# A one-hot adjacency built in PSUM: ScalarE empties and clears four banks per instruction instead of two

## The chip, the cores and the metric

The kernel runs on one core of one Trainium2 chip. The metric is the device time of one execution, in microseconds (us). Three runs of the kernel before gave 4199.42, 4205.75 and 4206.56 us, a median of 4205.75 us.

## The reference

The reference is two graph layers on 6250 nodes with 128 features and 206,250 edges (`src`, `dst`; the edges are ordered by destination and include one loop per node). The first layer is a typed attention layer. The second, which this change touches, sums over neighbours:

```python
agg = jax.ops.segment_sum(x[src], dst, num_segments=N)
h = (1.0 + eps) * x + agg
h = jax.nn.relu(_batchnorm(h @ W1 + b1, g1, be1))
h = jax.nn.relu(_batchnorm(h @ W2 + b2, g2, be2))
return h + x            # and a layer norm of x + this
```

## The kernel before

The kernel computes `agg` as a dense product. Eight consecutive destination nodes are a **window** (`WIN` = 8). For every window it builds a count matrix: how often each of the 6272 (padded) source nodes is the source of an edge into each of the eight nodes. A source is split into a low digit (0 to 127, the partition) and a high digit (0 to 48), so a window's counts are 128 partitions x `WC` = 49 * 8 = 392 columns, one PSUM bank. There are `NV` = 896 windows with the padding, and eight banks, `bank[w % 8]` for window w.

**Steps.** The 128 edges of one tile that fall into one window are one step. VectorE makes two one-hot matrices: `low_hot8` (line 1849, one instruction for eight steps) and `pair_hot` (line 1853, one instruction per step, 128x392). TensorE adds their product to the window's bank (line 1200, `start=False`). There are 2400 steps in 300 rounds of eight. Counted from the inputs, 2393 of them are real; they fill 884 windows, 2.71 steps each. `ARING` = 32 one-hots are kept, so VectorE may run 32 steps ahead of TensorE (line 1848 waits for the round four before).

**Emptying a bank.** ScalarE copies finished banks as f16 into `adj_stage`, then writes zeros over them (`copy` with scale 0, all through line 693). Eight windows are one unit; there are two stages, and the SyncE queue stores each unit to HBM (`adj_d`, line 554).

**The semaphores.** SyncE waits until TensorE has done the last step of a pair of windows (`finished_i` holds the step) and raises `windows_done` by one per pair (line 550). ScalarE waits for it, copies, waits for `windows_copied`, zeroes, and raises `windows_taken`. GpSimd's queue waits for `windows_taken` before it raises `has_room` (line 685), once for each **group of four steps**, with the number that the group's last step needs: window w needs `windows_taken` of at least w // 2 + 1 (`room_i`). TensorE waits for `has_room` and `pairs_hot` (line 1198 and 1199) at every fourth step. Both SyncE and GpSimd load their thresholds into registers as they go, eight at a time (the helper at line 386). SyncE's order for one unit is: signal the first pair of the next unit, wait for this unit's `windows_taken`, store it, signal the next unit's other three pairs.

**After the stage.** VectorE splits x into three bf16 parts (lines 1862 to 1865), SyncE loads the matrix of 56 windows at a time (line 575), and TensorE multiplies (line 1215).

Of the kernel before, what the change touches and what calls it, by code (L numbers as in the profile page):

```python
# [24 lines left out]
P = 128  # L25
# [50 lines left out]
def gnn_kernel(nc, x, src, dst, edge_type, node_type, Wk, bk, Wq, bq, Wv, bv, Wa, ba, rel_pri, rel_att,  # L76
# [22 lines left out]
    WC = NB * WIN  # L99
# [31 lines left out]
    with ExitStack() as ctx:  # L131
# [5 lines left out]
        def sem(name):  # L137
            if name not in sems:
                sems[name] = ctx.enter_context(nc.semaphore(name))
            return sems[name]  # L140

        psum = ctx.enter_context(nc.psum_tensor("psum", [P, 8 * 512], F32))[:, :]
# [130 lines left out]
        def hot_step_bf16(par, t):  # L273
# [69 lines left out]
                    for u in range(ARING // STRIDE)]  # L343
# [3 lines left out]
        iota_w = arena[:, A1:A1 + WC // 2].bitcast(F16)  # L347
# [6 lines left out]
        adj_stage = [work[:, ARING * P // 2 + u * STRIDE * WC // 2:ARING * P // 2 + (u + 1) * STRIDE * WC // 2].bitcast(F16)  # L354
                     for u in range(2)]
# [334 lines left out]
        def _(act):  # L690

            def copy(to, of, **kw):
                return act.activation(to, of, ACT.Copy, **kw)  # L693
# [160 lines left out]
                for j, to in enumerate((win_key, low_key)):  # L854
                    copy(to[:, b * 512:b * 512 + n], bank[2 * (b % 2) + j][:, 0:n]).then_inc(sem("keys_copied"), 1)

            def two_banks(j):
                return psum[:, 1024 * j:1024 * j + 1024].rearrange("p (w c) -> p w c", c=512)[:, :, 0:WC]

            def zero_banks(j):  # L860
                copy(two_banks(j), iota_w.unsqueeze(1).to_broadcast([P, 2, WC]), scale=0.0).then_inc(sem("windows_taken"), 1)

            act.wait_ge(sem("keys_copied"), 2 * -(-AG // 4))
            for j in range(4):
                zero_banks(j)
            with act.Fori(0, NV // (2 * STRIDE)) as i:
                for u in range(2):
                    act.wait_ge(sem(f"adj_stored{u}"), 16 * i + 1)
                    for j in range(4):
                        act.wait_ge(sem("windows_done"), (2 * i + u) * 4 + j + 1)  # L870
                        copy(adj_stage[u][:, 2 * j * WC:(2 * j + 2) * WC].rearrange("p (w c) -> p w c", c=WC),
                             two_banks(j)).then_inc(sem("windows_copied"), 1)
                        act.wait_ge(sem("windows_copied"), (2 * i + u) * 4 + j + 1)
                        zero_banks(j)

            act.wait_ge(sem("x1_split"), NB // EC)
# [3 lines left out]
            for m, y in ((0, y1), (1, y2)):  # L880
# [7 lines left out]
                for lo, hi in CH:  # L888
                    act.activation(y[:, lo:hi], y[:, lo:hi], ACT.Relu, bias=stat[:, 3:4],
                                   scale=stat[:, 2:3]).then_inc(sem("relu_done"), 1)  # L890
# [1067 lines left out]
```

## Time and profile before

| | |
|---|---|
| median of three runs | 4205.75 us |
| the profiled execution's own time | 4193.92 us |
| its span (first to last instruction) | 4192.1 us |
| mean granted TensorE clock | 0.858 |
| first and last step of the counting stage on TensorE | 2828.59 and 3612.73 us |

The span is what lies between the first and the last instruction of the profiled execution. Times inside it are counted from its start. Busy shares over the whole span mix stages with different limits, so the counting stage, about 2824 to 3622 us, is read by itself. An instruction's row gives its start and its length; in square brackets stands how long its engine had been idle before it and what ended that.

### The profile page before, as it was taken

The numbers are of one execution on the slowest core, as the hardware profiler recorded it, in microseconds if no ns is written. First come the engines' busy times: TensorE is split into PE (matmuls) and PEld (weight loads), VectorE is DVE, ScalarE is ACT, GpSimd is POOL, SyncE is SP. The second block draws the span as 40 slices with busy tenths as digits, with TensorE's granted clock in tenths as the row PEclk, the third lists the DMA queues.
The fourth block names the chain that finished last, engine by engine and source line by source line (L and its number), as shares of the span: only waits on it lengthen the run. The fifth ranks groups of instructions, "written<-read, shape, count | busy, mean of one in ns | idle before, by whom it ended". The sixth has DMA issues, their size and how long they took to land.

```text
span 4192.1 us, 88403 instructions
## 1 busy us (share of the span) xinstructions
PE 3209.4 (77%) x21793; PEld 2205.5 (53%) x21794; DVE 3059.2 (73%) x10669; ACT 1255.4 (30%) x1913; POOL 1773.6 (42%) x1814
## 2 busy tenths in 40 slices
PE   5987888788788888888888844866666666599993
PEld 4764655556556566556655534754434444355551
DVE  3568887777777777777777775779999999733335
ACT  3640111111111111111111110229888988500005
POOL 3026777777777777777777752310000000000000
PEclk9998898888888888887788866559999999899996
DMA  5343333333333333343333400002222222454431
GB/s 149 122 163 89 112 112 112 111 112 112 112 112 112 113 111 112 112 113 112 111 113 111 126 22 4 0 0 107 115 115 107 115 115 115 176 215 202 189 148 31
DMA packets 169363, 465.48 MB, mean 111 GB/s; under 512 B 57023, under 2 KB 90281, under 8 KB 167032
## 3 DMA queue, kind: packets, MB, share of 16 engines
q0 software_dynamic: 82336, 223.26, 18.8%
q1 hardware_dynamic: 80722, 236.06, 14.7%
q10 hardware_dynamic: 6080, 4.19, 0.5%
q14 instruction: 209, 1.71, 0.1%
q8 instruction: 16, 0.26, 0.0%
HBM read 335.70 MB, written 130.13 MB: 111 GB/s over the span
## 4 chain that ended last, share of the span: by engine, by line
PE 27%; POOL 27%; DVE 23%; issue 14%; DMA 3%; DVEq 2%; ACT 2%; ACTq 1%; SPq 1%; POOLq 0%
POOL arena L619 27%; PE psum L1215 11%; DVE arena L1853 11%; PE psum L1200 3%; DVE work L1849 3%; PE psum L956 2%; PE psum L1072 2%; PE psum L1161 2%; PE psum L1024 1%; DVE work L1544 1%; DVE acc L1569 1%; DVEq L381 1%; PE psum L960 1%; PE psum L1154 1%; PE psum L1163 1%
## 5 line engine op out<-in xcount | busy, mean ns | idle before, releaser
L619 POOL DMA_INDIRECT arena<-kvtab,work x1664 | 1592.6, 957 | 728.4 <-issue 504.4
L693 ACT ACTIVATE work<-psum 128x784 f16<-128x784 f32 (+4 forms) x972 | 702.4, 738 | 509.2 <-PE psum L1013 323.5
L1024 PE MATMUL psum<-Qsplit,work 128*128 x5028 | 682.0, 251 | 139.2 <-DVE work L1584 75.8
L1072 PE MATMUL psum<-work 128*128 128x136 f32 x3360 | 716.3, 347 | 46.2 <-DVE acc L1569 30.1
L1200 PE MATMUL psum<-arena,work 128*128 128x392 f16 x2400 | 514.0, 346 | 276.5 <-DVE arena L1853 188.8
L1024 PEld LDWEIGHTS psum<-Qsplit,work 128*128 128x128 bf16 x5028 | 498.1, 100 | 328.7 <-issue 192.3
L1072 PEld LDWEIGHTS psum<-work 128*128 128x128 f32 x3360 | 551.8, 230 | 154.2 <-DVE acc L1569 119.4
L1853 DVE TENSOR_SCALAR arena<-arena,keyslot 128x392 f16<-128x392 f16 x2400 | 580.0, 314 | 0.0
L1200 PEld LDWEIGHTS psum<-arena,work 128*128 128x128 f16 x2400 | 319.8, 144 | 470.4 <-issue 451.9
L1569 DVE TENSOR_TENSOR acc<-psum,acc 128x136 f32 x1680 | 485.0, 289 | 107.1 <-PE psum L1072 62.7
L1584 DVE TENSOR_TENSOR work<-arena,psum 128x512 f32<-128x512 f32 x416 | 275.7, 680 | 332.6 <-DMA arena<-kvtab,work 303.9
L803 ACT ACTIVATE psum<-psum 128x128 f32<-128x128 f32 x104 | 27.2, 262 | 1539.7 <-PE psum L1096 1539.7
L1544 DVE TENSOR_SCALAR work<-iota_f,work 128x128 f32<-128x128 f32 x1680 | 383.2, 305 | 5.7 <-PE psum L1072 3.4
L1879 DVE TENSOR_TENSOR acc<-psum,acc 128x8 f32 x896 | 148.9, 166 | 321.9 <-PE psum L1215 138.1
L693 ACT ACTIVATE psum<-arena 128x784 f32<-128x784 f16 x452 | 374.3, 829 | 14.2
L1590 DVE TENSOR_REDUCE work<-work 128x32 f32<-128x512 f32 x416 | 272.4, 675 | 0.0
L1646 DVE TENSOR_TENSOR work<-arena,psum 128x512 f32<-128x512 f32 x416 | 271.9, 673 | 0.0
L1013 PE MATMUL psum<-identb,work 128*128 128x128 bf16 x1680 | 131.1, 221 | 168.9 <-DVE work L1544 167.5
L1215 PE MATMUL psum<-work,Qsplit 128*128 128x448 f16 x1176 | 225.8, 355 | 29.0 <-DMA work<-adj_d 29.0
L1215 PE MATMUL psum<-arena,Qsplit 128*128 128x448 f16 x1176 | 223.8, 352 | 0.0
L1076 PE MATMUL psum<-work 128*32 128x145 f32 x3360 | 219.9, 340 | 0.0
L1849 DVE TENSOR_TENSOR work<-arena 128x1024 f16<-128x1024 f16 x300 | 205.4, 685 | 18.8 <-PE psum L1200 17.5
(329 smaller groups left out, 2694.5 us busy)
## 6 DMA issues: line engine op xcount, KB each, us to landing
adj_d<-work SPq DMA_DIRECT2D x112, 784.0 KB, 3.3
work<-adj_d SPq DMA_DIRECT2D x8, 5488.0 KB, 16.1
arena<-adj_d SPq DMA_DIRECT2D x8, 5488.0 KB, 15.7
arena<-kvtab,work POOLq DMA_INDIRECT x1664
kvtab<-work SPq DMA_DIRECT2D x49, 512.0 KB, 2.6
list_d<-work SPq DMA_DIRECT2D x420, 4.5 KB
work<-reset_d SPq DMA_DIRECT2D x104, 64.0 KB
work<-rec_d SPq DMA_DIRECT2D x105, 56.0 KB
```

The costliest lines, as they stand in the source:

```text
L619: return pool.indirect_dma_start(to, None, table, bass.IndirectOffsetOnAxis(ap=idx, axis=0))
L693: return act.activation(to, of, ACT.Copy, **kw)
L1024: last = mm(bank[Q_BANK[q]][:, j * P:(j + 1) * P], hotT[:, t * P:(t + 1) * P], Qsplit[:, bass.ds(regs[t] * (3 * P) + part * P, P)], start= ...
L1072: mm(bank[5 + t % RING // 2][:, t % 2 * 256:t % 2 * 256 + SUMW], hot_step((u + 1) % 2, t), rows3[:, t, 0:SUMW], start=True, stop=True).the ...
L1200: mm(psum[:, bass.ds(regs[j], WC)], low_hot8[u][:, :, j], pair_hot[u * STRIDE + j], start=False, stop=True, skip_group_check=True).then_in ...
L1215: last = mm(o, x1s[:, (hi * 3 + part_) * P:(hi * 3 + part_ + 1) * P], a3[:, :, hi * WIN:(hi + 1) * WIN], start=(hi == 0 and part_ == 0), s ...
L1544: last = v.tensor_scalar(hot_step(par, t), iota_f, key[:, t:t + 1], None, ALU.is_equal)
L1569: v.tensor_tensor(a, bank[5 + t % RING // 2][:, t % 2 * 256:t % 2 * 256 + SUMW], a, ALU.add).then_inc(sem("acc_done"), 1)
L1584: v.tensor_tensor(pr[q % 2].rearrange("e (t c) -> e t c", c=P), kv3[:, 4 * q:4 * q + 4, 0:P], bank[Q_BANK[q]].rearrange("e (t c) -> e t c" ...
L1590: v.tensor_reduce(att[:, q * 32:q * 32 + 32], pr[q % 2].rearrange("e (a d) -> e a d", d=DK), AX.X, ALU.add).then_inc(sem("att_made"), 1)
L1849: v.tensor_tensor(low_hot8[u], iota_l8, low_key[:, bass.ds(k * STRIDE, STRIDE)].unsqueeze(1) .to_broadcast([P, P, STRIDE]), ALU.is_equal)
L1853: last = v.tensor_scalar(pair_hot[q], iota_w, keyslot[:, q:q + 1], None, ALU.is_equal)
```

## The change

`two_banks(j)` (1024 columns of PSUM, two windows) becomes `four_banks(j)` (2048 columns, four windows). The two initial passes, the copies and the zeroings are issued half as often, each on four banks; `windows_taken` rises by two per zeroing, so that the thresholds of SyncE and GpSimd stay valid; ScalarE waits for the last pair of the four. Neither TensorE's, VectorE's, GpSimd's nor SyncE's program changes.

```diff
-            def two_banks(j):
-                return psum[:, 1024 * j:1024 * j + 1024].rearrange("p (w c) -> p w c", c=512)[:, :, 0:WC]
+            def four_banks(j):
+                return psum[:, 2048 * j:2048 * j + 2048].rearrange("p (w c) -> p w c", c=512)[:, :, 0:WC]
 
             def zero_banks(j):
-                copy(two_banks(j), iota_w.unsqueeze(1).to_broadcast([P, 2, WC]), scale=0.0).then_inc(sem("windows_taken"), 1)
+                copy(four_banks(j), iota_w.unsqueeze(1).to_broadcast([P, 4, WC]), scale=0.0).then_inc(sem("windows_taken"), 2)
 
             act.wait_ge(sem("keys_copied"), 2 * -(-AG // 4))
-            for j in range(4):
+            for j in range(2):
                 zero_banks(j)
             with act.Fori(0, NV // (2 * STRIDE)) as i:
                 for u in range(2):
                     act.wait_ge(sem(f"adj_stored{u}"), 16 * i + 1)
-                    for j in range(4):
-                        act.wait_ge(sem("windows_done"), (2 * i + u) * 4 + j + 1)
-                        copy(adj_stage[u][:, 2 * j * WC:(2 * j + 2) * WC].rearrange("p (w c) -> p w c", c=WC),
-                             two_banks(j)).then_inc(sem("windows_copied"), 1)
-                        act.wait_ge(sem("windows_copied"), (2 * i + u) * 4 + j + 1)
+                    for j in range(2):
+                        act.wait_ge(sem("windows_done"), (2 * i + u) * 4 + 2 * j + 2)
+                        copy(adj_stage[u][:, 4 * j * WC:(4 * j + 4) * WC].rearrange("p (w c) -> p w c", c=WC),
+                             four_banks(j)).then_inc(sem("windows_copied"), 1)
+                        act.wait_ge(sem("windows_copied"), (2 * i + u) * 2 + j + 1)
                         zero_banks(j)
```

The program order on ScalarE, at the head of the loop over units (`work<-psum` is the copy into `adj_stage`, `psum<-arena` the zeroing). Before, the first unit:

```order
L693 ACTIVATE psum<-arena 128x2x392 x4
L866 UNCONDITIONAL_BRANCH
L866 ISA
L870 ISA
L693 ACTIVATE work<-psum 128x784
L693 ACTIVATE psum<-arena 128x2x392
L870 REGISTER_ALU
L693 ACTIVATE work<-psum 128x784
L693 ACTIVATE psum<-arena 128x2x392
```

And after, at the same place:

```order
L693 ACTIVATE psum<-arena 128x4x392 x2
L866 UNCONDITIONAL_BRANCH
L866 ISA
L870 ISA
L693 ACTIVATE work<-psum 128x1568
L873 ISA
L693 ACTIVATE psum<-arena 128x4x392
L870 REGISTER_ALU
L693 ACTIVATE work<-psum 128x1568
L873 REGISTER_ALU
L693 ACTIVATE psum<-arena 128x4x392
```

Each unit now has two copies and two zeroings instead of four and four, and a register instruction for the wait of line 873 stands between a copy and its zeroing.

## Rows read from the trace of the kernel before

**Rows 1.** The page: busy time of the engines, share of the span, instructions.

```profile
PE 3209.4 (77%) x21793; PEld 2205.5 (53%) x21794; DVE 3059.2 (73%) x10669; ACT 1255.4 (30%) x1913; POOL 1773.6 (42%) x1814
```

**Rows 2.** One stretch: busy us of PE, PEld, DVE, ACT, POOL; clock; DMA.

```profile
2850.00:3600.00 750.00, 490.58 (x2296) 305.03 (x2295) 721.81 (x2649) 671.85 (x847) 0.00 (x0) 0.99 0.28 113
```

**Rows 3.** TensorE's group of 2850 to 3600: busy us, mean ns, idle before, releasers.

```profile
L1200 PE MATMUL psum<-arena,work 128*128 128x392 f16 x2296 | 490.9, 345 | 259.9 <-DVE arena L1853 184.4 <-POOLq L685 67.1 <-issue 1.4
```

**Rows 4.** Chain of waits by line, 2850 to 3600.

```profile
by line: DVE arena L1853 57.6%; DVE work L1849 16.5%; PE psum L1200 15.8%; issue 6.2%; ACT work L693 1.2%; DVEq L1849 1.2%; DVEq L1842 0.5%; ACT psum L693 0.5%; POOLq L386 0.3%; SPq L386 0.2%; POOLq L682 0.0%; SPq L559 0.0%; POOLq L685 0.0%
```

**Rows 5.** Timeline: one turn of the ring (32 steps) on VectorE.

```profile
3001.72 0.18 DVE L1845 COPY keyslot<-arena 128x32 f32 x1
...
3012.20 0.18 DVE L1845 COPY keyslot<-arena 128x32 f32 x1
```

**Rows 6.** ScalarE's groups of the whole program, by form.

```profile
L693 ACT ACTIVATE psum<-arena 128x784 f32<-128x784 f16 x452 | 374.3, 829 | 14.2
L693 ACT ACTIVATE work<-psum 128x784 f16<-128x784 f32 x448 | 362.9, 810 | 70.6 <-SPq L550 69.9
...
L693 ACT ACTIVATE work<-psum 128x512 f32<-128x512 f32 x111 | 60.2, 588 | 16.0 <-DMA rec_d<-work 10.0 <-PE psum L1000 3.9 <-SPq L455 1.6
```

**Rows 7.** Timeline: ScalarE back to back.

```profile
2999.72 0.81 ACT L693 ACTIVATE work<-psum 128x784 f16<-128x784 f32 x1
...
3000.55 0.83 ACT L693 ACTIVATE psum<-arena 128x784 f32<-128x784 f16 x1
3001.32 0.81 ACT L693 ACTIVATE work<-psum 128x784 f16<-128x784 f32 x1
```

**Rows 8.** Timeline: a zeroing, and TensorE released by GpSimd's queue; two places.

```profile
3008.47 0.83 ACT L693 ACTIVATE psum<-arena 128x784 f32<-128x784 f16 x1
...
3009.53 1.55 PE L1200 MATMUL psum<-arena,work 128*128 128x392 f16 x8 [1.36 <-POOLq L685]
3011.54 1.55 PE L1200 MATMUL psum<-arena,work 128*128 128x392 f16 x8 [0.46 <-DVE arena L1853]
...
3139.09 0.83 ACT L693 ACTIVATE psum<-arena 128x784 f32<-128x784 f16 x1
...
3140.07 1.31 PE L1200 MATMUL psum<-arena,work 128*128 128x392 f16 x5 [1.31 <-POOLq L685]
```

**Rows 9.** Timeline: TensorE starts a group, and ScalarE is released by SyncE; two places.

```profile
3051.46 1.22 PE L1200 MATMUL psum<-arena,work 128*128 128x392 f16 x6 [1.39 <-DVE arena L1853]
3051.91 0.82 ACT L693 ACTIVATE work<-psum 128x784 f16<-128x784 f32 x1 [0.49 <-SPq L550]
...
3087.70 0.88 PE L1200 MATMUL psum<-arena,work 128*128 128x392 f16 x4 [1.31 <-DVE arena L1853]
3088.32 0.82 ACT L693 ACTIVATE work<-psum 128x784 f16<-128x784 f32 x1 [0.26 <-SPq L550]
```

**Rows 10.** GpSimd's queue, line 386, 2900 to 3500: ns min/median/max.

```profile
L386 POOLq FUSED_REGOPS  x456: 147/147/153, 2907.2 to 3495.5; - x152
...
L386 POOLq TENSOR_LOAD <-arena x57: 562/567/1052, 2906.6 to 3493.3; - x57
```

**Rows 11.** Timeline: the stage's start.

```profile
2828.59 7.91 PE L1200 MATMUL psum<-arena,work 128*128 128x392 f16 x32 [6.35 <-POOLq L685]
...
2830.84 0.82 ACT L693 ACTIVATE work<-psum 128x784 f16<-128x784 f32 x1 [4.59 <-SPq L550]
```

**Rows 12.** Timeline: the stage's end, and what follows.

```profile
3611.43 1.30 PE L1200 MATMUL psum<-arena,work 128*128 128x392 f16 x4 [1.95 <-POOLq L685]
...
3621.53 0.83 ACT L693 ACTIVATE psum<-arena 128x784 f32<-128x784 f16 x1
...
3622.38 0.34 SPq L554 DMA_DIRECT2D adj_d<-work  x1
...
3625.71 0.34 SPq L575 DMA_DIRECT2D work<-adj_d  x1
...
3639.68 0.34 SPq L575 DMA_DIRECT2D arena<-adj_d  x1
...
3641.73 0.53 PE L1215 MATMUL psum<-work,Qsplit 128*128 128x448 f16 x1 [29.00 <-DMA work<-adj_d]
```

## The prediction

> **What bounds the kernel now.** I read the page first: VectorE (DVE) is busy for 73% of the span and ScalarE (ACT) for 30% [rows 1], which says little, because the change sits in one stage. The busy times by stretch come next. From 2850 to 3600 us VectorE is busy 721.8 of 750 us (96%), ScalarE 671.9 (90%), TensorE (PE) 490.6 (65%), at a granted clock of 0.99 of full speed, the 2.4 GHz level [rows 2]. So VectorE sets the pace and ScalarE is the runner-up with little to spare. The groups agree: TensorE idles 184 us for VectorE's one-hots, but 67 us for GpSimd's `has_room`, so a full bank is already sometimes the last thing it waits for [rows 3]. The chain of waits runs mostly over VectorE's one-hots (57.6% and 16.5%), with 15.8% over TensorE [rows 4].
>
> The paces, per half of the banks (four windows). The inputs give 2393 steps in 884 windows, 10.83 steps per half, 221 halves. VectorE makes 32 steps in 3012.20 - 3001.72 = 10.48 us [rows 5], 0.3275 us each: **3.55 us per half**. ScalarE back to back needs 0.83 from copy to zeroing and 0.77 from zeroing to copy [rows 7], twice per half: 3.20 us. Before the change the two are nearly independent: when TensorE fills one pair of banks, up to three others are being emptied, and the ring of 32 one-hots hides the rest.
>
> **What the change removes.** 448 instructions of ScalarE. Its copies cost 588 ns at 512 columns and 810 ns at 784 [rows 6], a slope of 0.816 ns per column. A copy of 1568 columns is then 0.810 + 784 x 0.816 ns = 1.45 us and a zeroing 0.829 + 0.64 = 1.47 us. Back to back: 1.45 + 0.02 (the wait for the copy, 0.83 - 0.81 [rows 7]) + 1.47 - 0.06 (0.83 - 0.77, their overlap) = 2.88 us per half, 0.32 less than before, 71 us over 221 halves. It is worth nothing by itself, since VectorE's 3.55 covers it.
>
> The Trainium skill ("ScalarE: Activation LUTs", section "What ACT_TABLE_LOAD costs") gives such an ACTIVATE as 186 ns + 0.833 ns per element. That makes 839 ns at 784 where the rows have 810 and 829, so they are a little under it [rows 6]; by the rule both long instructions would be 1.49 us, 0.06 us more per half than I take, some 13 us over the stage.
>
> **What it adds: a handover that closes on itself.** TensorE asks for room by groups of four steps, with the need of the group's last step. Where a group holds the end of half h+1 and the start of half h+2, its first steps too wait until half h is copied and zeroed. But then ScalarE, done with h, has nothing: h+1 is finished only by that very group. Before, the same group held up one pair while ScalarE had two finished pairs to go on with. So now ScalarE idles for the whole way round, which is:
> - end of the zeroing to TensorE's start, through GpSimd: 3140.07 - (3139.09 + 0.83) = 0.15 and 3009.53 - (3008.47 + 0.83) = 0.23 [rows 8]; I take the middle, 0.19;
> - TensorE's start to ScalarE's start, through SyncE: 3051.91 - 3051.46 = 0.45 where the first step of the group ended the window, 3088.32 - 3087.70 = 0.62 where it was the second [rows 9]; so 0.46, and 0.165 more per further step.
>
> By the inputs, of 221 halves 55, 59 and 48 end on the first, second and third step of a group, 162 in all, and 59 on the fourth, where nothing is shared. The mean position adds (59 + 2 x 48)/162 x 0.165 = 0.16. The idle time is 0.19 + 0.46 + 0.16 = **0.81 us**, and such a half takes 1.45 + 0.02 + 1.47 + 0.81 = 3.75 us. Where nothing is shared, a second half of a unit takes 2.88. A first half must wait for SyncE, which is queued on this unit's zeroing, issues the store (0.34) and only then signals the pair: 3622.38 - (3621.53 + 0.83) = 0.02 to the issue [rows 12], 0.34, and some 0.1 for the signal, 0.46 beyond 2.94, so 3.40. Mean 3.14. (In a shared half this wait of SyncE runs beside the 0.81 and costs nothing.) Together (162 x 3.75 + 59 x 3.14)/221 = **3.59 us per half** on the loop of ScalarE, against VectorE's 3.55. The runner-up becomes the bound, by a hair.
>
> **Its cover.** Within the loop TensorE must also do the rest of the half, eight steps per 3011.54 - 3009.53 = 2.01 us [rows 8]: 0.19 + 1.0 + 2.0 = 3.2 of 3.75 us, hidden. But GpSimd's queue loads eight thresholds every eight groups: 562 ns + 8 x 147 ns = 1.74 us [rows 10]. If that falls just behind the shared group (75 loads, one position in 2.7, so 28 times), TensorE's next group starts 0.19 us after the load instead of 1.0 us after the shared one began, at 1.9 instead of 1.2: 0.7 late, 0.2 more than the slack of 0.55. With the longer halves (up to 13 steps, counted from the inputs) it may be 0.6: 28 x 0.2 to 28 x 0.6 = 6 to 17 us. I take 8.
>
> **The sum.** Before, the first copy starts at 2830.84 [rows 11] and the last zeroing ends at 3622.36 [rows 12]. After, the first copy waits for four windows instead of two: TensorE starts at 2828.59 and does its first 32 steps in 7.91 us [rows 11], so 11 steps take 2.7 to 3.6 us, and the copy starts near 2832.3. Then 220 x 3.59 = 790 us to the last real half, 4 x 2.94 = 12 us for it and three empty ones, and 8 for the threshold loads: 2832.3 + 790 + 12 + 8 = 3642, which is 20 us later than 3622.36. What follows moves with it: the store's landing, the load at 3625.71 and the product at 3641.73 hang on the last zeroing [rows 12]. The second load of the matrix, at 3639.68 in the profile before, would be issued while the first still runs; if they shared the bandwidth the first would lose up to 8 us, and if they are served in order nothing; I take nothing. VectorE's splits end before the load, as they do now.
>
> So +20 us: 4214 from the profiled execution's own 4193.92, and 4226 from the median of 4205.75, which lies 12 us above that execution. **I predict 4226 us.**
>
> Bounds. The way round at its shortest, all on the low rows (0.15, 0.45) and no loads exposed: 3.59 - 0.04 = 3.55, which is VectorE's pace, and the stage ends at 2832 + 220 x 3.55 + 12 = 3625, +3. Below VectorE's pace it can't go, so a gain has only the ends: in the tail ScalarE runs through empty windows at 2.88 instead of 3.20 per half, 1 us. At the longest: a hop of 0.23 instead of 0.19 (162 x 0.04 = 6), the loads at 17 (+9), instructions 0.06 longer in each half (+13): 28 on 20, near +48.
>
> **Rivals.**
> - *VectorE keeps the pace (not slower).* If the way round is nearer 0.7 than 0.8 us, or if the ring of 32 steps absorbs it, the stage stays at VectorE's 96% and only the ends move, by -1 to +3: 4207 us. For it: the gap between the two paces is 0.04 us. Against it: 162 of 221 halves are shared, and the loop has no slack of its own. It decides below an idle time of 0.75 us. To this belongs the hope that fewer, larger instructions pay: the Trainium skill ("Perfetto Trace Analysis", section "Optimizing Scalar/DVE Operations") says that grouping can improve throughput if the engine is saturated. ScalarE at 90% with VectorE at 96% is not the saturated one here [rows 2], so by the rows its freed 71 us are not spent.
> - *The loads of thresholds lie in the loop.* If each of the 75 loads of GpSimd holds TensorE for 1.1 us beyond the group it has, that is 83 us instead of 8, and 4300 us. For it: the 67 us that TensorE already waits for line 685 [rows 3]. Against it: the load may run while ScalarE empties a half.
> - *The change frees ScalarE and something gains (faster).* Shorter instruction lists let ScalarE answer earlier, TensorE's 67 us of room waits shrink, and VectorE's last 4% of idle time closes: at best 10 us, 4196 us. Nothing in the rows shows VectorE waiting for room.
>
> **How the numbers follow.** The forecast 0.5, VectorE's pace 0.28, loads in the loop or a longer way round (+50 and more) 0.15, faster 0.07. A change under 0.2% (8 us) can't be told from none in this kernel. The forecast's own spread lies a fifth below 8 us, VectorE's pace almost all within it: slower 0.4 + 0.02 + 0.15 + a little, same the rest. Slower 0.6, same 0.32, faster 0.08. The range, 4198 to 4280, leaves out half of the rival of the loads and the best of the gains.
>
> **What would show it.** In the profile after, ScalarE's copies at 1.45 and zeroings at 1.47 us; ScalarE's idle time before copies in the stage up from 64 us to some 120 or more, with SyncE's line 550 as releaser and most waits near 0.8 us; TensorE's idle time for line 685 well above 67 us; VectorE's busy share down to 94% or less, waiting for TensorE at line 1849. If VectorE stays at 96%, the loop's price was too high. If ScalarE's copies wait 1.5 us and more, the GpSimd or SyncE queues are in the loop. If the clock of the stage falls from 0.99, the cause is another one.

## The result: 2.6% slower, and the profile after

The changed kernel takes 4315.16 us (median of 4 runs, 4308.78 to 4322.06) against 4206.16 us for the kernel before on the same chip: ratio 1.0262, 95% interval 1.024 to 1.0284. The forecast was 4226 us, 20 us more than before, with a range up to 4280. The direction was right, the size was missed by a factor of more than five, and the time lies outside the range.

All of it is in the counting stage. Its length is best taken from SyncE's first store of a unit to its last, since what lies ahead of the stage shifts by some 20 us from execution to execution. The rows are the store's line in the two profiles, with the starts of the first and the last of 112. Before:

```profile
L554 SPq DMA_DIRECT2D adj_d<-work x112: 332/335/389, 2838.2 to 3622.4; - x112
```

After:

```profile
L554 SPq DMA_DIRECT2D adj_d<-work x112: 332/335/390, 2838.2 to 3739.8; - x112
```

That is 784.2 us before and 901.6 us after, 117 us more. The busy times of 2850 to 3600 us after answer to [rows 2]:

```profile
2850.00:3600.00 750.00, 473.87 (x2005) 282.58 (x2004) 640.88 (x2325) 546.80 (x370) 0.00 (x0) 0.88 0.24 98
```

VectorE fell from 721.8 to 640.9 us busy (96% to 85%) and ScalarE from 671.9 to 546.8 (90% to 73%). Both have room, so neither is the bound by its work. TensorE did 2005 steps in this window instead of 2296, and its granted clock fell from 0.99 to 0.88. Next, the groups of the same window:

```profile
L1200 PE MATMUL psum<-arena,work 128*128 128x392 f16 x2005 | 474.1, 386 | 274.8 <-POOLq L685 160.4 <-DVE arena L1853 70.0 <-issue 43.6
L693 ACT ACTIVATE psum<-arena 128x1568 f32<-128x1568 f16 x185 | 274.3, 1483 | 16.9
L693 ACT ACTIVATE work<-psum 128x1568 f16<-128x1568 f32 x185 | 273.1, 1476 | 186.7 <-SPq L550 186.5
L1849 DVE TENSOR_TENSOR work<-arena 128x1024 f16<-128x1024 f16 x251 | 172.8, 689 | 100.2 <-PE psum L1200 91.9 <-DVE keyslot L1845 6.8
```

ScalarE waits 186.5 us for SyncE's signal (64.0 before), TensorE 160.4 us for room (67.1 in [rows 3]), VectorE 91.9 us for TensorE (17.0). The mean of a step on TensorE is 386 ns instead of 345. And the chain of waits has changed its owner, against [rows 4]:

```profile
by line: PE psum L1200 26.9%; ACT work L693 16.8%; ACT psum L693 16.3%; DVE arena L1853 15.4%; issue 13.0%; POOLq L386 5.3%; DVE work L1849 3.3%; POOLq L685 0.6%; SPq L386 0.5%; POOLq L682 0.4%; SPq L554 0.3%; DVEq L1849 0.3%; DVEq L1842 0.
```

VectorE's two lines have gone from 74% of it to 19%; the copy, the clearing and TensorE's steps make 60%, GpSimd's loads of thresholds 5.3%.

One turn of the way round, in the timeline of after:

```profile
3011.63 1.48 ACT L693 ACTIVATE psum<-arena 128x1568 f32<-128x1568 f16 x1
...
3013.38 0.88 PE L1200 MATMUL psum<-arena,work 128*128 128x392 f16 x4 [1.21 <-POOLq L685]
3013.84 1.48 ACT L693 ACTIVATE work<-psum 128x1568 f16<-128x1568 f32 x1 [0.73 <-SPq L550]
...
3015.41 1.48 ACT L693 ACTIVATE psum<-arena 128x1568 f32<-128x1568 f16 x1
```

The clearing ends at 3013.11, TensorE starts 0.27 us later, ScalarE's next copy 0.46 us after that: idle for 0.73 us, with every engine waiting for the next. From the copy's start to the clearing's start it is 1.57 us. All such turns can be sorted by the step of its group on which the half ends, counted from the inputs. Where that is the first step, ScalarE's wait has a median of 0.73 us; on the second it is 0.90, on the third 1.06. Each further step adds 0.165 us, as a way round through TensorE must. The turn after it is of another kind:

```profile
3016.37 3.82 PE L1200 MATMUL psum<-arena,work 128*128 128x392 f16 x13 [2.11 <-POOLq L685]
3017.04 0.17 PEld L1200 LDWEIGHTS psum<-arena,work 128*128 128x128 f16 x1 [0.16 <-issue]
...
3017.36 0.17 PEld L1200 LDWEIGHTS psum<-arena,work 128*128 128x128 f16 x1 [0.16 <-issue]
...
3019.60 1.48 ACT L693 ACTIVATE work<-psum 128x1568 f16<-128x1568 f32 x1 [2.71 <-SPq L550]
```

TensorE had idled 2.11 us, and its steps now start 0.33 us apart instead of 0.165: the lower level of its clock, 1.2 GHz. ScalarE waits 2.71 us. I call this a slow spell. The pause ahead of it was GpSimd's: its queue began to load eight thresholds at 3013.55 and had the last at 3015.94, and raised `has_room` only then. Over the 223 copies after the first, ScalarE waits 226 us: 33 waits are under 0.65 us, 135 between 0.65 and 1.15, 12 up to 1.45, and 43 above that, 83 us together, of which 39 waits (76 us) fall in slow spells. Two stretches of 25 us, one at full clock and one with slow spells, which differ in their pauses too:

```profile
3375.00:3400.00 25.00, 14.54 (x74) 9.68 (x73) 23.96 (x89) 19.62 (x14) 0.00 (x0) 1.00 0.29 117
3475.00:3500.00 25.00, 16.87 (x63) 9.02 (x61) 18.82 (x68) 16.56 (x13) 0.00 (x0) 0.77 0.23 96
```

At full clock 74 steps, at 0.77 only 63 (before the change it was 76.5 on average).

Last, a row that must be read with care: 70.0 us of TensorE's idle time are put down to VectorE's one-hots. The counts of steps say otherwise. VectorE's and TensorE's instructions from 2815 us on, after:

```profile
2815.00:3000.00 185.00, 119.86 (x496) 0.84 0.22 90
2815.00:3000.00 185.00, 112.13 (x472) 66.80 (x472) 0.84 0.22 90
```

VectorE is 496 - 472 = 24 one-hots ahead. At 161 points, 5 us apart, it was never less than 18 ahead, so no step waited for it. In the kernel before it was 538 against 536 at the same point, and 4 ahead on average: there TensorE took each one-hot as it came. The lead says who bounds a stage at once.

What those 70.0 us mostly are, and the 43.6 us that the same line puts down to "issue", stands in a row of TensorE's own queue: at the head of every round of eight steps it loads eight bank addresses (line 381).

```profile
L381 PEldq TENSOR_LOAD <-arena x251: 588/594/1770, 2849.5 to 3596.9; - x126
```

Of the 74 waits put down to VectorE 59, and all 55 put down to "issue", ended within 0.42 us of the end of such a load: 95 of the 113.6 us. One of them began at 2959.00, behind a group that had waited for room, and took 1.39 us; the next round started at 2960.72, after 1.36 us of idle time. The kernel before has the same loads, and no run takes them away, so what they add to the loss is not shown.

### The profile page after: what moved, and what is told of

Read it like the earlier page. It is cut to its first block, busy times and chain, and to the rows that moved or that the text cites. A ratio compares the mean times of both kernels' runs of the same rounds, so it can differ in the third digit from the quotient of the medians.

```text
span 4309.7 us, 88178 instructions
## 1 busy us (share of the span) xinstructions
PE 3269.5 (76%) x21793; PEld 2228.9 (52%) x21794; DVE 3067.6 (71%) x10669; ACT 1205.7 (28%) x1463; POOL 1770.7 (41%) x1814
## 4 chain that ended last, share of the span: by engine, by line
PE 29%; POOL 26%; issue 15%; DVE 14%; ACT 8%; DMA 3%; DVEq 2%; POOLq 2%; ACTq 1%; SPq 1%
POOL arena L619 26%; PE psum L1215 10%; PE psum L1200 6%; ACT work L693 4%; ACT psum L693 4%; DVE arena L1853 3%; PE psum L956 2%; PE psum L1072 2%; PE psum L1161 1%; POOLq L386 1%; DVE work L1544 1%; PE psum L1024 1%; DVE acc L1569 1%; DVEq L381 1%; PE psum L960 1%
## 5 line engine op out<-in xcount | busy, mean ns | idle before, releaser
L693 ACT ACTIVATE work<-psum 128x1024 bf16<-128x1024 bf16 (+3 forms) x748 | 669.9, 915 | 667.3 <-PE psum L1013 316.2
L1200 PE MATMUL psum<-arena,work 128*128 128x392 f16 x2400 | 569.7, 387 | 340.5 <-POOLq L685 206.6
L1200 PEld LDWEIGHTS psum<-arena,work 128*128 128x128 f16 x2400 | 338.8, 149 | 571.0 <-issue 543.7
L693 ACT ACTIVATE psum<-arena 128x1568 f32<-128x1568 f16 x226 | 335.0, 1483 | 20.6
```

What stands on the lines that cost most here:

```text
L1200: mm(psum[:, bass.ds(regs[j], WC)], low_hot8[u][:, :, j], pair_hot[u * STRIDE + j], start=False, stop=True, skip_group_check=True).then_in ...
```

## The experiments

Every run was timed against the kernel before on the same chip. "Stage" is the time from the first to the last store of a unit in each profile.

| kernel | median us | ratio to before, interval | stage us |
|---|---|---|---|
| before | 4206 | 1 | 784 |
| changed | 4315 | 1.0262 (1.024 to 1.0284) | 902 |
| changed, run again | 4319 | 1.0275 (1.0258 to 1.0292) | 903 |
| copy 4, clear 2 + 2 | 4243 | 1.0066 (1.0045 to 1.0087) | 815 |
| copy 2 + 2, clear 4 | 4228 | 1.0037 (1.0019 to 1.0056) | 800 |
| SyncE signals earlier | 4317 | 1.0248 (1.0229 to 1.0266) | 889 |
| more products for the clock | 4349 | 1.0333 (1.0309 to 1.0357) | 920 |
| half the columns (half of the counts left out) | 4293 | 1.0203 (1.0186 to 1.022) | 871 |
| one register less | 4339 | 1.0314 (1.0297 to 1.0332) | 913 |
| GpSimd loads twice | 4504 | 1.0703 (1.0685 to 1.0721) | 1076 |
| thresholds two at a time | 4311 | 1.0255 (1.0231 to 1.0278) | 891 |
| the same, half the columns (half of the counts left out) | 4285 | 1.0193 (1.0176 to 1.021) | 864 |
| room for two steps | 4293 | 1.0219 (1.0202 to 1.0236) | 872 |
| before, one-hot ahead of the key wait | 4192 | 0.9971 (0.9958 to 0.9983) | 770 |
| before, that and two thresholds | 4190 | 0.9967 (0.9956 to 0.9978) | 772 |
| copy 2 + 2, clear 4, with all the edits | 4193 | 0.9979 (0.9969 to 0.9989) | 776 |

### Each half of the change alone

Copies of four banks, each pair cleared and given back by itself (here and below `...` stands for lines left out; here they define `two_banks` as in the kernel before):

```diff
...
             def zero_banks(j):
-                copy(four_banks(j), iota_w.unsqueeze(1).to_broadcast([P, 4, WC]), scale=0.0).then_inc(sem("windows_taken"), 2)
+                for n in (2 * j, 2 * j + 1):
+                    copy(two_banks(n), iota_w.unsqueeze(1).to_broadcast([P, 2, WC]), scale=0.0).then_inc(sem("windows_taken"), 1)
```

> Four banks are copied by one instruction, but cleared by two of two banks each, and each gives its pair back at once. Theory A (a closed way round: ScalarE clears, GpSimd gives room, TensorE ends the shared group, SyncE signals, ScalarE copies): the first pair comes back 0.65 us earlier, and the way round runs beside the second clearing. ScalarE's period falls from 4.06 us per four windows to about VectorE's 3.55 and the ratio to before is 0.999 to 1.006. Theory B (the SyncE and GpSimd queues, with their register loads, are what ScalarE waits for): they are as late as in the changed kernel and the ratio stays above 1.015. Theory C (long instructions of ScalarE in themselves hold the other engines up): half of the loss stays, about 1.013.

And copies of two banks as each pair is done, one clearing of four:

```diff
...
-                        act.wait_ge(sem("windows_done"), (2 * i + u) * 4 + 2 * j + 2)
-                        copy(adj_stage[u][:, 4 * j * WC:(4 * j + 4) * WC].rearrange("p (w c) -> p w c", c=WC),
-                             four_banks(j)).then_inc(sem("windows_copied"), 1)
-                        act.wait_ge(sem("windows_copied"), (2 * i + u) * 2 + j + 1)
+                        for n in (2 * j, 2 * j + 1):
+                            act.wait_ge(sem("windows_done"), (2 * i + u) * 4 + n + 1)
+                            copy(adj_stage[u][:, 2 * n * WC:(2 * n + 2) * WC].rearrange("p (w c) -> p w c", c=WC),
+                                 two_banks(n)).then_inc(sem("windows_copied"), 1)
+                        act.wait_ge(sem("windows_copied"), (2 * i + u) * 4 + 2 * j + 2)
```

> Copies of two banks, each as soon as its pair is done; one clearing of four banks. Theory A: the first pair's copy (0.81 us) moves into the idle time of about 0.9 us, so the loop is 0.9 + 0.81 + 1.5 + about 0.1 = 3.3 us and VectorE sets the pace again: ratio 1.000 to 1.008. Theory B: 1.015 or more. Theory C: about 1.013.

Stage 815 and 800 us: of the 117 us, 86 and 102 come back. Both still issue a quarter fewer instructions than the kernel before and keep a long one (the copy of 1476 ns, the clearing of 1483), so long instructions in themselves are not the harm; what counts is that one link of the way round has become shorter. The second, in the window 2850 to 3600:

```profile
L1204 PE MATMUL psum<-arena,work 128*128 128x392 f16 x2256 | 467.5, 349 | 281.8 <-POOLq L685 147.4 <-DVE arena L1857 91.9 <-issue 42.2
L693 ACT ACTIVATE work<-psum 128x784 f16<-128x784 f32 x416 | 331.8, 817 | 98.0 <-SPq L550 96.5
```

A row worth a pause: TensorE still waits 147 us for room, hardly less than in the changed kernel (160 us), yet the time is nearly that of before. Waits for room that go with 117 us in the one kernel go with 16 in the other, so their sum is not a price. VectorE's lead was 5 to 29 here, 18 on average: neither side bounds this stage throughout, and the ring absorbs most of the waits. The remaining 16 and 31 us were under a third of the loss; the forecasts of theory A, up to 1.006 and 1.008, held for the second; the first lies just above its edge, with an interval that reaches over it.

### SyncE's store

```diff
-                    signal_pairs(steps[4 * u:4 * u + 1])
+                    signal_pairs(steps[4 * u:4 * u + 2])
                     store_windows(2 * i + u, u)
-                    signal_pairs(steps[4 * u + 1:4 * u + 4])
+                    signal_pairs(steps[4 * u + 2:4 * u + 4])
...
```

(and the same for the last two units, behind the loop).

> The changed kernel, but SyncE signals the next unit's second pair before it waits for the store of this unit, so the store's issue (0.34 us and its register work) is out of the way round. Theory A: the store matters only in the quarter of the first halves that share no group, and where it is late: 0 to 15 us below the changed kernel, ratio 1.023 to 1.026. Theory B: SyncE's store stands in every second way round, 112 x 0.4 = 45 us are gained, ratio 1.015.

12 us of the stage, and the ratio of 1.0248 overlaps that of the changed kernel. As the way round has it, SyncE's store is a small part.

### The clock: more products, and shorter steps

```diff
+                        if j % 4 == 3:
+                            mm(psum[:, bass.ds(regs[j] + WC, 512 - WC)], low_hot8[u][:, :, j], pair_hot[u * STRIDE + j][:, 0:512 - WC],
+                               start=False, stop=True, skip_group_check=True)
                         mm(psum[:, bass.ds(regs[j], WC)], low_hot8[u][:, :, j], pair_hot[u * STRIDE + j],
...
```

> The changed kernel with one more product of 120 columns (into the unused columns of the same bank) ahead of every fourth step, to keep TensorE's granted clock up; it stands behind the shared steps of a group, so it does not lengthen the way round. Theory D (the fallen clock, 0.88 instead of 0.99, makes up half of the loss): if the clock returns to 0.97 or more, the stage runs at the 72 steps per 25 us of its warm stretches instead of 67.8, which is 50 us, ratio about 1.014. Theory A without D: TensorE's clock is a consequence only, ratio 1.026 or a little above.

The clock of 2850 to 3600 came to 0.90, hardly above 0.88, and the added products cost 18 us. The experiment did not make the state that it was to test, so it says nothing on what the clock is worth. The next takes away what a slow spell costs instead, by multiplying half the columns:

```diff
-                        mm(psum[:, bass.ds(regs[j], WC)], low_hot8[u][:, :, j], pair_hot[u * STRIDE + j],
+                        mm(psum[:, bass.ds(regs[j], WC // 2)], low_hot8[u][:, :, j], pair_hot[u * STRIDE + j][:, 0:WC // 2],
...
```

> The changed kernel, whose TensorE multiplies only the first 196 of the 392 columns of each one-hot (the upper half of each window's counts is left out). A step then costs at the lower clock about what a full one costs at the higher (0.165 us). Theory D (slow spells of TensorE inside the way round): the waits of ScalarE above 1.45 us, 43 in the changed kernel, 39 of them in slow spells, mostly vanish, and 40 to 60 us of the 110 come back, ratio 1.012 to 1.017. Theory A alone (the way round is latency of semaphores and ScalarE's own work, TensorE's speed hardly counts): at most 15 us, ratio 1.023.

Its window:

```profile
2850.00:3600.00 750.00, 413.08 (x2072) 280.90 (x2072) 663.99 (x2408) 564.35 (x383) 0.00 (x0) 0.50 0.25 102
```

The clock stayed at 0.50, the lower level, for the whole stage, and it still ran 30 us faster: its steps of 196 columns at 1.2 GHz start 0.16 us apart, as those of 392 do at 2.4. Waits above 1.45 us fell from 43 to 14. So the slow spells are worth about 30 of the 117 us. That is less than the 40 to 60 which theory D expected, and more than the 15 allowed without it.

### The gap between a copy and its clearing

```diff
-                             four_banks(j)).then_inc(sem("windows_copied"), 1)
-                        act.wait_ge(sem("windows_copied"), (2 * i + u) * 2 + j + 1)
+                             four_banks(j)).then_inc(sem("windows_copied"), 2)
+                        act.wait_ge(sem("windows_copied"), (2 * i + u) * 4 + 2 * j + 2)
```

> The changed kernel, but windows_copied rises by two, so the wait between a copy and its clearing compares with the register value that the copy's wait already holds, and the register instruction between them goes. Between a copy's end and its clearing lie 0.09 us in the changed kernel and 0.02 before. Theory A: all 221 halves have this gap on the way round, so 0.07 x 221 = 15 us come back, ratio 1.022. If the gap is not due to the register instruction, or ScalarE is not on the way round: no change, 1.026.

It missed. The register instruction is gone, and the gap is still there:

```profile
3001.82 1.48 ACT L693 ACTIVATE work<-psum 128x1568 f16<-128x1568 f32 x1 [1.52 <-SPq L550]
3003.39 1.48 ACT L693 ACTIVATE psum<-arena 128x1568 f32<-128x1568 f16 x1
```

3003.39 - 3001.82 = 1.57 us as in the changed kernel. So the 0.09 us belong to the long copy. This kernel was even slower than the changed one (1.0314 against 1.0262 and 1.0275, a stage 11 to 12 us longer; the rest of the difference lies ahead of the stage), and the profile shows where. ScalarE's queue now has a wait of its own ahead of every copy, which the changed kernel does not have there:

```profile
L870 ACTq EVENT_SEMAPHORE  x182: 17/17/17, 2852.1 to 3597.0; - x182
```

It starts 0.06 us ahead of the copy, and from the start of the half's last step to the start of the copy it is 0.52 us instead of 0.46 where that step is the first of its group, and 0.06 more than in the changed kernel in each of the other cases too. Over some 190 turns that makes 11 us. The edit took nothing out of the way round and put 0.06 us into it, and the stage got longer by just about that: here an addition to the way round counted in full.

### GpSimd's loads

```diff
+                load_counts(POOL_, room_i[:, bass.ds(i * 8, 8)], 1, NV // 2 + 4)
                 for n in load_counts(POOL_, room_i[:, bass.ds(i * 8, 8)], 1, NV // 2 + 4):
```

> The changed kernel with GpSimd loading its eight thresholds twice (1.74 us more per eight groups, 75 times). Theory B (GpSimd's loads stand in the way round): 75 x 1.1 to 1.74 = 80 to 130 us slower than the changed kernel, ratio 1.045 to 1.057. My own price (28 of 75 loads exposed, 0.2 to 0.6 us each): doubling exposes the load by 1.7 us in those 28 and some more elsewhere, 40 to 60 us, ratio 1.036 to 1.041; if the loads are all hidden, under 15 us.

174 us more in the stage, 2.3 us for each of 75 loads, and beyond both forecasts. I took a load for 1.9 us; by the trace it is 2.39 us from its start to its last register, so the second one costs nearly its whole length. Of this kernel's 86 waits above 1.45 us, some 70 fall in slow spells. The chain of waits of 2850 to 3600:

```profile
by line: POOLq L386 26.9%; PE psum L1201 18.3%; ACT work L694 18.2%; ACT psum L694 17.0%; issue 16.0%; DVE arena L1854 1.1%; POOLq L682 1.0%; POOLq L686 0.9%; DVE work L1850 0.3%; ACTq L874 0.2%; SPq L550 0.2%; SPq L554 0.1%; DVEq L1850 0.0
```

From this I concluded that the single load, too, was a large part of the loss, and tested it by taking it off the way round:

```diff
-                for n in load_counts(POOL_, room_i[:, bass.ds(i * 8, 8)], 1, NV // 2 + 4):
-                    pool.wait_ge(sem("windows_taken"), n)
-                    pool.sem_inc(sem("has_room"), 1)
+                for q in range(4):
+                    for n in load_counts(POOL_, room_i[:, bass.ds(i * 8 + 2 * q, 2)], 1, NV // 2 + 4):
+                        pool.wait_ge(sem("windows_taken"), n)
+                        pool.sem_inc(sem("has_room"), 1)
```

> The changed kernel, with GpSimd loading two thresholds at a time (0.56 + 2 x 0.165 = 0.89 us per two groups) instead of eight (0.56 + 8 x 0.165 = 1.88 us per eight groups). It loads more in all, 300 x 0.89 = 267 us instead of 141, but never longer than TensorE takes for two groups (2.0 us). Theory B (the long load stands in the way round; the chain of waits gives it 6.2% of the stage): 40 to 70 us come back, ratio 1.010 to 1.017. If the loads only look critical and it is the total that counts: slower than the changed kernel, above 1.026.

> The same, and TensorE multiplies only 196 of the 392 columns (half of the counts left out). If slow spells are a cause of their own beside the loads: another 10 to 25 us, ratio 1.005 to 1.011. If the slow spells only follow the loads (TensorE pauses, then is slow): no further gain against two thresholds at a time, within 0.3%.

That conclusion fell. The loads' share of the chain halved and more (5.3% to 2.1% of it), but the stage got only 10 us shorter and the ratio did not move (1.0255). With half the columns on top, the stage is 864 us, 27 us less than with two thresholds alone and 7 less than with half the columns alone. That is a little above the 10 to 25 us forecast and not the "no further gain" of the other case: the slow spells cost their 27 to 30 us with or without the long loads. The single load of 2.4 us is nearly covered; the second one, in the doubled kernel, has no cover left. What a cost is worth when doubled is not what it is worth.

### The shared group itself

```diff
-            then(v.tensor_scalar(room_t, turned[:, 3:P:4], 1, None, ALU.arith_shift_right))
+            then(v.tensor_scalar(room_t, turned[:, 1:P:2], 1, None, ALU.arith_shift_right))
...
-                        if j % 4 == 0:
-                            pe.wait_ge(sem("has_room"), 2 * k + j // 4 + 1)
+                        if j % 2 == 0:
+                            pe.wait_ge(sem("has_room"), 4 * k + j // 2 + 1)
+                        if j % 4 == 0:
```

(and the tables and loads of thresholds to match).

> The changed kernel, with room given for two steps at a time instead of four (1200 thresholds instead of 600, loaded four at a time). By the inputs 118 of 221 halves then end on the second step of a group and share nothing, against 59, and where a group is shared the half ends on its first step, so the way round has its shortest form, 0.73 us. Theory A (the shared group closes the way round): the mean idle time of ScalarE falls from 1.04 us to 0.75 or less, the stage gets 40 to 65 us shorter, ratio 1.011 to 1.017. If the idle time is there whether or not a group is shared: at most 15 us, ratio 1.022 or more.

> The changed kernel once more, on the same chip as the run with room for two steps, as its measure: 1.024 to 1.028.

The stage is 31 us shorter, the ratio 1.0219 against 1.0275 on the same chip: less than the 40 to 65 us of theory A, more than the 15 of the other case, so both forecasts missed. Of ScalarE's waits 113 now lie between 0.6 and 0.8 us, the short form of the way round, against 61. But the mean idle time fell only from 1.04 to 0.90 us, not to 0.75, and waits above 1.45 us are still 32. Sorted by the inputs, the halves that share nothing have a median wait of 0.69 us here and the others 0.73. So the shared group is a part of the cause and not the whole: halves that share nothing wait too.

### What ScalarE's freed time is worth

The kernel before, with one edit on VectorE and then with the thresholds too; and copies of two, clearing of four, with SyncE's earlier signal, two thresholds at a time and the same edit on VectorE:

```diff
-                then(v.tensor_copy(keyslot, win_key[:, bass.ds(i * ARING, ARING)]))
+                link.mark(v.tensor_copy(keyslot, win_key[:, bass.ds(i * ARING, ARING)]))
...
+                    if u == 0:
+                        link.reach()
                     for j in range(STRIDE):
...
```

> The kernel before, where VectorE makes the round's low one-hot between its copy of 32 keys and the wait for that copy, so the 0.25 us it idles there 75 times are filled. If VectorE's pace bounds the stage before the change: 75 x 0.25 = 19 us less, ratio 0.9955. If the room in the banks bounds it as much: 0 to 8 us.

> The kernel before with VectorE's low one-hot made while its key copy lands, and GpSimd's thresholds loaded two at a time. The first alone gave 0.9971. VectorE's pace bounds the stage, and TensorE's waits for room (67 us before) are hidden behind it: at most 5 us more, ratio 0.996.

> Copies of two banks, clearing of four, SyncE's second pair signalled ahead of the store, thresholds two at a time, and VectorE's low one-hot made while its key copy lands. Copies of two with clearing of four alone gave 1.0037. Theory A with B: the way round is back under VectorE's pace with room to spare, ratio 0.996 to 0.999, no better than the kernel before with the same two edits, as ScalarE's freed time is worth nothing. If fewer instructions of ScalarE pay after all: below 0.995.

Ratios 0.9971, 0.9967 and 0.9979, with overlapping intervals: the first is a version that beats both kernels, the one before by 14 us, which shows that VectorE's pace did bound most of the stage before. The profile has the 0.25 us gaps gone:

```profile
L1849 DVE TENSOR_TENSOR work<-arena 128x1024 f16<-128x1024 f16 x292 | 201.0, 688 | 3.8
```

The third has a quarter fewer instructions on ScalarE in the stage than the first, and gains nothing over it. ScalarE's freed time is worth nothing here, in every version.

## Why the prediction was wrong in size

Point by point, by its own steps.

- **What bounds the stage before: right.** VectorE at 96%; filling its gaps gained 14 us where 19 were there to gain, so room in the banks held some of it.
- **What the change removes is worth nothing: right.** 448 instructions went and ScalarE's busy share fell from 90 to 73%, for nothing.
- **A handover that closes on itself: right as a mechanism.** The rows after show it link by link, the waits by position (0.73, 0.90, 1.06 us) have its form, and each half of the change undone gave back 86 and 102 of 117 us. The form was right and the price too low. The forecast makes ScalarE's idle time 0.65 us per half on average (0.81 where a group is shared, 0.20 where not); 1.04 was measured. The next points say where the rest lies.
- **TensorE's start after a clearing, 0.19 us: it is 0.27.** I took it from the two rows of before in which room was late [rows 8]. In the changed kernel, some 130 such starts at full clock have a median of 0.27. Over some 190 halves that is 16 us.
- **Where the halves end: 55, 59 and 48 on the first, second and third step.** This count leaves out two steps that carry no edge but stand in the schedule. With them it is 48, 59 and 56 of 221, and 58 on the fourth, and the waits in the trace sort by this count. It is worth 2 us.
- **A long copy, 1.45 + 0.02 us: it is 1.57 from its start to its clearing's start** (1.476 recorded, and 0.09 behind it). The slope of 0.816 ns came from rows that end where their record ends, and the extra 0.1 us is beyond that. The clearing is 1.483 where I had 1.47. Together 25 us. The rule of the Trainium skill that I had weighed and set aside ("ScalarE: Activation LUTs", section "What ACT_TABLE_LOAD costs", 186 ns + 0.833 ns per element, so 1.49 us) was the better figure for the length: 1.476 and 1.483 were measured.
- **59 halves that share nothing take 3.14 us: the step that failed by its logic.** In them I let ScalarE go on at once (2.88). But TensorE needs room one clearing earlier, and then its own time for the half: 0.27 us, 10.83 steps at 2.01/8 us = 2.72, and 0.45 to ScalarE, 3.44 us in all. Where the half before had no idle time, it has only 3.05. I had set TensorE's 3.2 us against 3.75 as covered, and left out that the cover is gone just in those halves. Such halves have 57 of the waits in the trace, 40 us together, where the forecast has 0.20 us each. Only 31 of them were under 0.65 us. Without the 8 above 1.45 us, which are in the next point, it is 23 us against 10: 13 us.
- **The clock: missed altogether, and put among the things that would make "the cause another one".** The change makes TensorE pause. Of 51 slow spells 48 began shortly behind a pause of over 1.5 us, though of 102 such pauses only 62 had slow steps soon after them. Those steps stand on the way round. With steps of half the columns, 30 us came back; whether a slow spell also makes the next pause, no run shows. The mean excess of the long waits says the same: 39 waits in slow spells, 76 us, where the usual 0.88 us each would make 34. The 42 us between are an upper reading, as other delays lie in those waits too.
- **GpSimd's loads, 8 us: about right, by two errors that met.** The load is 2.39 us, not 562 + 8 x 147 ns = 1.74: the sum of [rows 10] leaves out a check behind each value and the time between instructions. And it held TensorE's group in 22 places, not 28, for some 17 us. Two at a time gave 10 in the stage.
- **The bounds.** 16 + 25 + 13 + 30 to 42 is 84 to 96 us, and the stage took 117 - 20 = 97 more than forecast. The sum is made from rows after the fact, only the 30 us of the slow spells come from an experiment, and the parts are not independent. So I would not trust the split below 10 us, and TensorE's own loads of addresses may have a share in it. My upper bound of +48 took each hop a little longer, but every hop at the row it was read from, and no hop that the rows of before could not show.

By the rivals: VectorE keeping the pace is out (85% busy, 24 one-hots ahead). The loads of thresholds in the loop forecast 4300 us, which is close to the 4315 measured, but for a reason that the runs refute: its 83 us would have come back with two thresholds at a time, and 10 did. A time near the mark does not make a mechanism.

## What to carry to other kernels

When buffers are handed over in larger pieces, count how many pieces are left: with eight banks in four pieces two are always in hand, with two pieces there is one being filled and one being emptied, and every latency between them is on the path, however little each engine is busy. Price such a loop by all its links, the filling engine's own time for a piece among them, and not only where the pieces touch; and look at the clock behind the pauses that the change will make: here most slow spells of TensorE began behind them, and they cost 30 us. To see which side bounds a ring, count both sides' instructions up to a few points in time: a lead near nothing (4 of 32 in the kernel before) says that the filling side bounds it, one that never falls (18 to 30 in the changed kernel) that the emptying side does, and one that swings (5 to 29 with copies of two and clearing of four) that both do in turn.

## What the runs showed of the hardware that I had not expected

- TensorE's granted clock in the stage was 0.99 with 65% of the time busy before and 0.88 with 63% busy after; its steps went from 0.165 to 0.33 us apart behind pauses of about 2 us, but not behind each of them. With steps of half the columns (busy 55%) it stayed at 0.50 for the whole stage.
- A copy of 1568 columns by ScalarE records 1476 ns, but the clearing that waits for it starts 1.57 us after its start; at 784 columns it is 810 ns and 0.83 us. The gap grew from 0.02 to 0.09 us with the length, and did not go with the register instruction between them.
- A load of eight thresholds by GpSimd's queue takes 2.39 us, though its load instruction is 0.57. Once per eight groups it cost some 10 us in the whole stage, and 2.3 us each when doubled.
- TensorE's queue takes 0.59 us for a load of eight bank addresses, and up to 1.77 us; 95 us of its idle time in 750 ended right behind one.
